# Attention key rows copied into zero-padded buffers by DMA instead of by ScalarE

**Profiler page.** How to read it: one execution, slowest core, us unless ns; L and a number is a source line. 1 busy time by engine, 2 the same in 40 slices (tenths; PEclk the granted TensorE clock), 3 DMA queues, 4 the chain that set the end, 5 groups by cost and what they waited for, 6 DMA issues and landing times.

```text
span 671.8 us, 13001 instructions
## 1 busy us (share of the span) xinstructions
PE 541.0 (81%) x3552; PEld 376.0 (56%) x3553; DVE 451.1 (67%) x979; ACT 359.2 (53%) x675; POOL 305.6 (45%) x658
## 2 busy tenths in 40 slices
PE   0601699999996999999999999998731599999960
PEld 0501588888874554455444554442431488888860
DVE  4699366666632888888888888881338466566645
ACT  1340355555521147888888888879400255555530
POOL 4374588888842111222222232111320478888840
PEclk9999999999999999999999999999855599999995
DMA  8660011111114343544455454510131111111106
GB/s 271 199 207 1 24 44 48 47 43 43 47 42 88 75 90 93 136 101 105 112 113 115 99 111 93 135 35 24 49 90 35 24 37 48 43 43 47 43 32 187
DMA packets 110376, 54.08 MB, mean 81 GB/s; under 512 B 72896, under 2 KB 96832, under 8 KB 110336
## 3 DMA queue, kind: packets, MB, share of 16 engines
q1 hardware_dynamic: 105216, 43.10, 25.2%
q0 software_dynamic: 5120, 10.50, 5.3%
HBM read 30.89 MB, written 22.68 MB: 80 GB/s over the span
## 4 chain that ended last, share of the span: by engine, by line
PE 59%; DVE 20%; issue 7%; POOL 5%; DMA 5%; ACT 3%; SPq 1%; POOLq 0%; DVEq 0%; ACTq 0%
PE MISC L1203 10%; PE S L1230 9%; PE PVB L1258 8%; DVE mx L1057 5%; PE ST L1243 4%; PE ST L1195 4%; PE S L1187 3%; PE S L1189 2%; PE ST L1189 2%; PE ST L1187 2%; PE S L1188 2%; PE ST L1188 2%; POOL big L544 2%; PE ST L1211 2%; DVE x_sb L859 1%
## 5 line engine op out<-in xcount | busy, mean ns | idle before, releaser
L1057 DVE TENSOR_REDUCE mx<-S 128x1 f32<-128x512 f32 x256 | 170.2, 682 | 36.1 <-PE S L1230 34.4
L731 ACT ACTIVATE big<-ST 128x1024 f32<-128x1024 f32 x128 | 130.3, 1021 | 26.2 <-PE ST L1243 24.5
L1230 PE MATMUL S<-stack,qz 128*128 128x512 f32 x256 | 116.3, 454 | 7.5 <-DMA qz<-qk_hop 2.9
L1203 PE MATMUL MISC<-w_exp,stack 128*128 x640 | 95.8, 292 | 2.7 <-DVE big L1006 2.7
L997 DVE TENSOR_TENSOR big<-ST,big 128x512 f32<-128x512 f32 x80 | 55.3, 691 | 60.6 <-ACT big L703 47.2
L1230 PEld LDWEIGHTS S<-stack,qz 128*128 128x128 f32 x256 | 48.9, 191 | 75.6 <-DVE mx L1057 45.2
L544 POOL DMA_INDIRECT big<-x_tok,row_now x80 | 80.1, 1002 | 13.4 <-issue 13.4
L554 POOL DMA_INDIRECT y_tok<-big,row_now x80 | 79.7, 997 | 12.5 <-issue 9.5
L1203 PEld LDWEIGHTS MISC<-w_exp,stack 128*128 128x128 f32 x640 | 81.2, 190 | 3.5 <-issue 3.5
L1243 PE MATMUL ST<-stack,kz 128*128 128x512 f32 x256 | 81.8, 402 | 0.6 <-ACT big L731 0.3
L1000 DVE TENSOR_TENSOR stack<-ST,stack 128x512 fp32r<-128x512 f32 x80 | 55.3, 691 | 25.1 <-ACT stack L707 25.1
(11 more groups left out here) (166 smaller groups left out, 913.2 us busy)
## 6 DMA issues: line engine op xcount, KB each, us to landing
stack<-qk_hop SPq DMA_DIRECT2D x16, 512.0 KB, 3.9
qk_hop<-qk_hl SPq DMA_DIRECT2D x96, 64.0 KB, 2.0
big<-in_w_gate_up SPq DMA_DIRECT2D x8, 512.0 KB, 5.0
x_tok<-xn_v SPq DMA_DIRECT2D x4, 1024.0 KB, 6.8
att_hop<-o_sb SPq DMA_DIRECT2D x16, 256.0 KB, 4.1
qz<-qk_hop SPq DMA_DIRECT2D x64, 48.0 KB
big<-in_w_down SPq DMA_DIRECT2D x8, 256.0 KB, 5.4
yg<-y_tok SPq DMA_DIRECT2D x16, 128.0 KB, 2.2
```

Of the source, the lines that this page charges most:

```text
L731: act.activation(prob[:, cp, b, :, :].rearrange("p c s -> p (c s)"), ST[k % 2][:, :], ACT.Exp, scale=HD ** -0.5).then_inc(a_exp, 1)
L1057: dve.tensor_reduce(mx[:, c % 2, u:u + 1], SB[u % 2][:, :], X, ALU.max).then_inc(a_max, 1)
L1203: ins = pe.matmul(y_p, src[:, r, P * k:P * (k + 1)], flat[:, ds(w_down + (2048 + 256 * k), 2 * D)], start=(k == 0 and part == 0), stop=(k ...
L1230: pe.matmul(SB[u % 2][:, :], qz[:, b, P * ch:P * (ch + 1)], k_st(r), start=True, stop=True).then_inc(a_s, 1)
```

**Starting point.**

| | before |
|---|---|
| median of 3 runs | 673.51 us (672.97 to 673.54) |
| the profiled execution | 673.53 us, span 671.8 us |
| TensorE matmul busy | 541.0 us (81%) |
| VectorE busy | 451.1 us (67%) |
| ScalarE busy | 359.2 us (53%) |
| key copies, ScalarE (L741) | 64, 40.0 us, mean 625 ns |
| exponentials, ScalarE (L731) | 128, 130.3 us, mean 1021 ns |
| transfer `qk_hop<-qk_hl`, 64 KB, issue to landing | 2.0 us, median |
| transfer `nd<-att_hop`, 64 KB, issue to landing | 2.2 us, median |
| transfer `att_hop<-o_sb`, 256 KB, issue to landing | 4.1 us, median |

**Task.**

```python
x = x + 0.5 * ffn(layernorm(x), W_gate, We_gate, We_in, We_out)
x = x + attn(layernorm(x), Wqkv, bqkv, Wo, bo)
x = x + 0.5 * ffn(layernorm(x), W_gate, We_gate, We_in, We_out)

def attn(x, Wqkv, bqkv, Wo, bo):            # B = 4, S = 512, D = 128
    qkv = (x @ Wqkv.T + bqkv).reshape(B, 16, S, 24)
    q, k, v = jnp.split(qkv, 3, axis=-1)    # 8 wide each
    p = jax.nn.softmax(jnp.einsum('bhsd,bhtd->bhst', q, k) / math.sqrt(8), axis=-1)
    return jnp.einsum('bhst,bhtd->bhsd', p, v).reshape(B, S, D) @ Wo.T + bo
```

**Patch.** The key copies leave ScalarE's program. SyncE's program issues a transfer from `stack` to `kz` for each band, both in on-chip memory, 25 rows of 2 KB, with the same two conditions (the tile is stacked, the old keys are read). Bands 2 and 3 stand first in a turn; bands 0 and 1 of the next tile stand behind the reading back of the attention output. TensorE waits on a semaphore for each band instead of a common one.

```diff
-        a_qz, a_kz, v_ones = [sem(f"a_qz{b}") for b in range(NB)], sem("a_kz"), sem("v_ones")
+        a_qz, a_kz = [sem(f"a_qz{b}") for b in range(NB)], [sem(f"a_kz{b}") for b in range(NB)]
+        v_ones = sem("v_ones")
...
+            def fill_kz(it, c, b):
+
+                n, r, rows = tile_no(it, c), c % 4, slice(32 * b, 32 * b + KROWS + 1)
+
+                wait(sp, a_st, n * 8 + b - 3)
+                sp.wait_ge(a_stacked[r], quarter_no(it, c) * 16 + 16)
+                sp.dma_start(kz[rows, b, :].bitcast(f32), k_st(r)[rows, :].bitcast(f32)).then_inc(a_kz[b], 16)
...
             def turn(it, c):
                 ok = lambda n: it is not None or 0 <= n < TILES
+                if ok(c):
+                    fill_kz(it, c, 2)
+                    fill_kz(it, c, 3)
                 if ok(c + 2):
                     fill_qz(it, c + 2, 3)
...
                 if ok(c - 1):
                     out_read(it, c - 1)
+                if ok(c + 1):
+                    fill_kz(it, c + 1, 0)
+                    fill_kz(it, c + 1, 1)
                 if ok(c + 3):
                     fill_qz(it, c + 3, 2)
...
-            def fill_kz(it, c, b):
-
-                n, r = tile_no(it, c), c % 4
-                act.wait_ge(a_stacked[r], quarter_no(it, c) * 16 + 16)
-
-                wait(act, a_st, n * 8 + b - 3)
-                rows = slice(32 * b, 32 * b + KROWS + 1)
-                act.activation(kz[rows, b, :], k_st(r)[rows, :].bitcast(f32), ACT.Copy).then_inc(a_kz, 1)
...
-                    if k < 2 and ok(c):
-                        fill_kz(it, c, k + 2)
-                    if 4 <= k < 6 and ok(c + 1):
-                        fill_kz(it, c + 1, k - 4)
...
                 if cp == 0:
-                    pe.wait_ge(a_kz, n * NB + b + 1)
+                    pe.wait_ge(a_kz[b], n * 16 + 16)
```

**Estimate beforehand.** TensorE was taken to bound the body of attention (busy 44.46 of 45.00 us), ScalarE the last two tiles. Gaining 1.0 us in each of these, 2 us in all, gave 671.6 us, range 669.5 to 679.0 us.

**Outcome.** Run time went up by 4.2%.

The changed kernel took 700.93 us (699.31 to 705.75, 4 runs) against 673.52 us before in the same comparison: a ratio of 1.042, 95% interval 1.0368 to 1.0472. That is 27.4 us slower; 671.6 us had been forecast, with 679.0 us as the upper end.

The account below looks back on a forecast made before the run.

Parts of the forecast that it names:

- The other chains of SyncE have slack enough for four issues of 0.35 us: SyncE's queue in attention: apart from bands 0 and 1, its other work leaves room for four issues of 0.35 us.
- Band 0's transfer lands half a microsecond ahead: Behind the attention output's read-back: issued near 391.5 us, landed near 393.8 us, wanted by TensorE at 394.33 us.
- The way to the slower side, 678.5 us: Behind the read-back's small packets band 0 lands 0.5 us late in some 14 turns: 7 us cost; slower had chance 0.25.
- Taking the copies away there should bring nearly nothing: Body of attention: ScalarE's key copies, 2.5 us a tile, hold nobody up, so removing them gains nearly nothing.
- The gain of 2 us at the end: Last two tiles: two key copies fewer on ScalarE ahead of the output copy, 1.0 us gained for each tile.

**Why the prediction was wrong.**

**The main cause.** SyncE issues the transfers of attention one after the other, and each turn it also has to sit out two round trips of its own transfers. Before the change it had about 1.3 us a turn to spare (11.1 us of waits for other engines from 300 to 430 us). The four key transfers of a tile added about 3.07 us of issuing to its round and made it about 17 us, longer than the 14.9 us that TensorE needs for a turn. From then on SyncE set the pace, and 3.3 us of those waits were left: eleven turns grew from 14.99 to 17.65 us on average, 29 us. With ScalarE's copies kept and four transfers a tile added that nobody waits for, the kernel took 692.65 us, 18.6 us more than before: about two thirds of the loss without one late key. With the key transfers issued from ScalarE's queue it took 673.35 us, beside 674.01 us of the kernel before: the packets themselves cost nothing that the times show.

**"The other chains of SyncE have slack enough for four issues of 0.35 us": this step failed, twice.** The price is that of the query transfers beside them (median 0.346 us); the key transfers took 0.698 us each. And the slack was not summed over the round: at about 1.3 us a turn, four issues of 0.35 us, 1.4 us in all, would already have used it up, and the 3.07 us that the four took went far beyond it. With 32 rows in each transfer instead of 25 the issue took 0.518 us, and the time went down from 700.93 to 694.14 us.

**"Band 0's transfer lands half a microsecond ahead": this failed too, as a consequence.** From its issue to TensorE's start it took 2.45 us (2.23 us of transfer, 0.23 us until the matmul started), near the 2.2 us assumed. But its issue was placed on the clock of the kernel before. Once SyncE fell behind, the read-back and with it band 0 fell behind, and TensorE waited up to 2.9 us for it. With bands 0 and 1 issued ahead of the read-back, TensorE waited for a key once, for 0.2 us, from 270 to 460 us, and the kernel took 680.25 us. There 6.2 us of loss stayed; VectorE waited 7.3 us for the read-back, and why that came late isn't settled.

**The way to the slower side, 678.5 us, named the right place and too small a price.** It took the lateness as a fixed 0.5 us a turn at one matmul, where waits of up to 2.9 us came, and it left out the issuing itself, which cost 18.6 us in the run with transfers that nobody waits for. With only bands 0 and 1 as transfers behind the read-back the kernel took 682.07 us, less than a third of the loss for half of the issues; TensorE waited 5.9 us for keys in it from 270 to 460 us, against 15.5 us with all four bands.

**"Taking the copies away there should bring nearly nothing" was right.** ScalarE's exponentials only waited longer for TensorE (89.0 us instead of 24.5).

**The gain of 2 us at the end was the right mechanism, too large.** The last three turns took 32.67 us before and 31.93 us after, 0.7 us less; with bands 0 and 1 issued earlier they took 31.30 us (452.62 to 483.92), 1.4 us less. With the copies kept on ScalarE and transfers added that nobody waits for they stayed at 32.67 us (465.31 to 497.98). (The forecast's own terms, 673.5 less 2, give 671.5 and not 671.6 us.)

The Trainium skill bears on this in the page "DMA: Bandwidth & Descriptors", section "Issuing engines are not separate DMA queues": transfers issued from several engines share the same DMA engines, and spreading the issue saves only the issuing sequencer's time, "which is usually small relative to the DMA itself". The run with the transfers issued from ScalarE's queue agrees that the issuing engine's time is what was to be saved; which DMA engines moved the packets no run here shows. The saved time wasn't small, 0.70 us of issue beside 2.23 us to landing: moved from SyncE's full queue to ScalarE's it was worth about 27 us.

How the loss divides between the issuing and the late band 0 isn't settled: the two go together, and no run has late keys alone. The two slower runs in which no key, or one by 0.2 us, came late lose 18.6 us (four issues a tile that nobody waits for) and 6.2 us (bands 0 and 1 issued ahead of the read-back).

**What to carry to other kernels.**

Before work goes to a queue of transfers, add up that queue's round as one would an engine's: all its issues, and each round trip that it sits out in order. What is left of the turn is its slack, and its waits for other engines measure it: about 1.3 us a turn here. When they nearly vanish from the profile, as here from 11.1 to 3.3 us in 130 us, look at the queue as the bottleneck. If a transfer must be added there, put it into a gap in which the queue waits anyway, or issue it from an engine that has time.

**What the runs showed of the hardware that was not expected.**

The price of an issue went with the shape of the transfer and not with its bytes: 0.698 us for 25 rows of 2 KB (50 KB), 0.518 us for 32 rows (64 KB), 0.39 us for the 24 rows of queries in the changed kernel, which come from off-chip memory and so don't compare directly. ScalarE's queue paid 0.705 us for 25 rows. The page "DMA: Bandwidth & Descriptors" of the Trainium skill, section "Why a DMA increments its semaphore by 16 and not by 1", says that a transfer is spread over the largest number of engines up to 16 that divides its rows, and that the issuing sequencer itself writes the rest of the 16 increments. That fits the order of the counts 25 and 32. The packets of SyncE's queue fit too: the changed kernel has 1920 more than the kernel before (107136 and 105216), 30 for each of 64 transfers of 25 rows, and with 32 rows it has 3072 more, 48 for each. Beyond the rows that is 5 and 16 packets, and 5 and 16 are the largest such divisors of 25 and 32; that each engine adds one packet of its own is an inference.

After the wait of 2.28 us for a key TensorE came back slower. Over 397.5 to 400.5 us the granted clock was 0.50, the lower level of 1.2 GHz, after 2.5 us in which the engine was busy for 0.32 us:

```profile
395.00:397.50 2.50, 0.32 (x1) 0.00 (x1) 1.69 (x3) 0.00 (x0) 0.00 (x0) 0.96 0.42 80
397.50:400.50 3.00, 2.90 (x12) 1.16 (x12) 0.78 (x2) 1.17 (x2) 0.46 (x1) 0.50 0.25 79
```

(Columns: window; length and busy time of TensorE, its weight load, VectorE, ScalarE and GpSimd; granted clock; DMA share; GB/s.) The timeline has the score pair at 1.22 us there, against 0.73 us behind a shorter wait at 414.58 us, and the eight matmuls of the values at 1.70 us, against 1.07 us at 402.14 us. A late key thus cost TensorE about another 1.1 us in that turn (0.49 + 0.63). Three more stretches of 3 us, from 309, 363.5 and 432 us, had a granted clock of 0.50 to 0.52; TensorE had waited 2.88, 2.86 and 1.65 us for the same kind of scores shortly before. At 1.1 us each the four would make some 4 us of the 27.4 us, an estimate from the one turn. It doesn't follow every long wait: behind one of 2.93 us the granted clock from 344 to 347 us was 1.00.
